# Attention and FFN on one core: maximum couples spaced within a run of score tiles, and an earlier split of the first half of the sums

## The chip, the cores and the metric

One NeuronCore of a Trainium2 chip runs the whole program. The metric is the device time of one execution in microseconds, as the median of several runs; the profile is of one execution by the hardware profiler.

## The reference, cut to what matters

```python
q, k, v = (split_heads(x @ w) for w in (w_q, w_k, w_v))     # x (4, 1024, 128), 16 heads of 64
attn = softmax(einsum('bnqd,bnkd->bnqk', q, k) * 64 ** -0.5)
o = einsum('bnqk,bnkd->bnqd', attn, v)                       # heads joined again to 1024
y = layernorm_affine(o @ w_proj + b_proj + x)
x = layernorm(x + y)
x = layernorm(x + (silu(x @ w_gate.T) * (x @ w_up.T)) @ w_down.T)   # weights are int / 127
```

## The kernel before

The attention goes over 32 pairs of heads (4 batches x 8 pairs), one after the other: three pairs written out, a loop of two pairs a turn, and the last pair by itself. Behind them come the norms and the feed-forward part in groups of 512 tokens. Each engine runs its own program in order; semaphores tie them together. In pair p three pairs are in work: the scores and the weighing of pair p, the projections and the row maxima of the next pair n = p + 1, and the division and output projection of the pairs before, q = p - 1 and r = p - 2.

TensorE's order in a pair sets the order of the rest. First the seam: keys of n into a ring slot (`project`, L737), queries of n, output projection of r (`project_o`, L838), values of n (`project_values`, L744). Then 16 steps. Before the change each step is a couple of maximum tiles of n (`max_tiles`, L781), which serve a stabilising maximum of each row, and a score tile of p (`score`, L801 and, for the subtraction of the maximum, L806). Behind steps 4, 8, 12 and 15 come the visits to the weighing: the four tiles named in `VISITS` are multiplied with the values (`weigh`, L819). So the score tiles go in runs: 0 to 4, 5 to 8, 9 to 12, 13 to 15. At step 8 the two halves of the sums of q are spread over the partitions (`spread_sum`, L830) and before tile 14 the maxima are turned (`turn_max`, L787).

PSUM is the tight store. A ring of two slots of two banks holds in turn K, O, V, the score tiles and SPREAD; a user of a slot waits until the one two before it has been read (`ring_free`). Three more banks, `side_bank`, take the couples: a couple fills two, and waits until the first maximum of the couple before has been taken (`row_max` of 2m - 1).

ScalarE takes the exponential of each score tile (L592) into eight slots of `probs`, keeps `k_hi`, `q_hi`, `v_slot`, and makes the high part of the sums (`split_sum`, L608). GpSimd adds the eight probability tiles of each half of a pair (7 + 7 adds, L480, into `prob_sum`). VectorE takes two maxima for a couple (L1012), the low parts `k_lo` (L1006) and `q_lo` (L1000), the low part of the sums (`split_sum`, L1034), the join of the maxima (L1022), `o_norm` (L1043) and the addition to `y_tok` (L1048). Score tile 0 of a pair needs the ring slot that the addition to `y_tok` reads.

Before the change VectorE ends a pair with the join, `o_norm` of q, and the split of the first half of p, which waits for ScalarE's split at the end of ScalarE's pair. The second half is split in the next pair, behind step 4. `norm_o`, the splits and GpSimd's adds all read two tensors of SBUF.

Of the kernel before, what the change touches and what calls it, by code (L numbers as in the profile page):

```python
# [16 lines left out]
def attention_ffn_program(nc, x, w_q, w_k, w_v, w_proj, b_proj, ln_gamma, ln_beta, w_gate, w_up, w_down, out):  # L17
# [35 lines left out]
    MAXJ = 2 * KT  # L53
    assert D == 128 and S == 1024 and DH * 2 == 128 and PB == 8

    with ExitStack() as ctx:
# [160 lines left out]
        LAST = PAIRS - 1  # L217

        VISITS = {4: (0, 1, 2, 3), 8: (4, 5, 6, 7), 12: (8, 9, 10, 11), 15: (12, 13, 14, 15)}
        SPREAD_AT = 8  # L220
        TURN_BEFORE = 14
        RING_USERS = ["K", "O", "V", "S0", "S1", "S2", "S3", "S4", "S5", "S6", "S7", "S8", "SPREAD", "S9", "S10", "S11",
# [2 lines left out]
        def ring_of(user):  # L225
            return ring_ps[RING_USERS.index(user) % 2]
# [307 lines left out]
        def _(act):  # L534
# [19 lines left out]
            def keep_q(n):  # L554

                act.wait_ge(q_proj, n.times(1, 1))
                act.activation(q_hi[n.parity][:, :], side, ACT.Copy, scale=Q_SCALE).then_inc(q_high, 1)
# [43 lines left out]
            def split_sum(q, c, last=False):  # L601

                act.wait_ge(summed, q.times(2 * ADDS, (c + 1) * ADDS))
                if last:
                    act.wait_ge(summed_late, (c + 1) * ADDS)
                if not q.begin:
                    act.wait_ge(sum_spread, q.times(1))
                act.activation(sum_split[:, 0, c, :, :], prob_sum[q.parity][:, c, :, :], ACT.Copy).then_inc(sum_high, 1)  # L608
# [27 lines left out]
            def pair(p, behind, last):  # L636
                n, q = p.step(1), p.step(-1)
                first = behind == 0
                if not last:
                    keep_k(n, ring_of("K"), first)  # L640
                    keep_q(n)
                    keep_v(n, ring_of("V"), first)
                for step in range(STEPS):
                    exp(p, step, first, last)
                    if step == 4 and behind:
                        split_sum(q, 1)
                    if step == SPREAD_AT and behind:
                        keep_sum(q, ring_of("SPREAD"), behind == 1)
                    if step == 8:
                        keep_o(p, 0, behind < 2)  # L650
                    if step == 11 and last:
                        first_norm(Pair(act, 0, 0))
                if not last:
                    split_sum(p, 0)
                    keep_max_rows(n)
                keep_o(p, 1, False)

# [9 lines left out]
            def first_norm(g):  # L667
                if not g.early:
                    act.wait_ge(r1_ready, g.times(1, -1))
                apply(g, 0, split_tiles(t_buf[g.parity]), split_tiles(y_tok[:, g.cols()]), t_ready)  # L670
# [41 lines left out]
        def _(pe):  # L712
# [57 lines left out]
            def max_tiles(n, m, first=False):  # L770

                qt, half = m // 2, m % 2
                if m == 0 and not first:
                    pe.wait_ge(q_low, n.times(1, 1))
                    pe.wait_ge(k_high, n.times(1, 1))
                if m == 1 and not first:
                    pe.wait_ge(m_rows, n.times(1))
                if m:
                    pe.wait_ge(row_max, n.times(2 * MAXJ, 2 * m - 1))
                for h in range(2):  # L780
                    mm = pe.matmul(side_bank[(2 * m + h) % 3], q_hi[n.parity][ROWS[h], qt * 128:(qt + 1) * 128],  # L781
                                   k_hi[n.parity][ROWS[h], half * 512:(half + 1) * 512], start=True, stop=True)
                mm.then_inc(max_scores, 1)
# [6 lines left out]
            def score(p, step, absent):  # L790

                s, c, kt = p.parity, step // KT, step % KT
                dst = ring_of(f"S{step}")
                keys, queries = slice(kt * 128, (kt + 1) * 128), slice(c * 512, (c + 1) * 512)
                ring_free(p, f"S{step}", absent)
                if step == 0:
                    pe.wait_ge(q_low, p.times(1, 1))
                    pe.wait_ge(k_low, p.times(1, 1))
                for t, (k, q) in enumerate(((k_hi, q_hi), (k_lo, q_hi), (k_hi, q_lo))):
                    for h in range(2):  # L800
                        pe.matmul(dst[:, h * 512:(h + 1) * 512], k[s][ROWS[h], keys], q[s][ROWS[h], queries],  # L801
                                  start=t == 0, stop=False)
                if step == 0:
                    pe.wait_ge(m_here[s], p.second(32, 32))
                for h in range(2):
                    mm = pe.matmul(dst[:, h * 512:(h + 1) * 512], ones[ROWS[h], :], m_tile[s][ROWS[h], queries],  # L806
                                   start=False, stop=True)
                mm.then_inc(scores, 1)
# [68 lines left out]
            def pair(p, behind, last):  # L877
                n, q, r = p.step(1), p.step(-1), p.step(-2)
                absent = (("K", "V") if last else ()) + (() if behind else ("SPREAD",)) + (() if behind == 2 else ("O",))
                if not last:  # L880
                    pe.wait_ge(w_here[n.parity], n.second(16, 16))
                    pe.wait_ge(x_here, n.batch(16, 16))
                    ring_free(p, "K", absent)
                    project(w_slot[n.parity], x_slot, 1, ring_of("K"), k_proj)
                    project_q(n)
                if behind == 2:
                    ring_free(p, "O", absent)
                    project_o(r, ring_of("O"))
                if not last:
                    ring_free(p, "V", absent)  # L890
                    project_values(w_slot[n.parity], x_slot, ring_of("V"))
                for step in range(STEPS):
                    if not last:
                        max_tiles(n, step)
                    score(p, step, absent)
                    if step == SPREAD_AT and behind:
                        ring_free(p, "SPREAD", absent)
                        spread_sum(q, ring_of("SPREAD"))
                    for old in VISITS.get(step, ()):
                        if old == TURN_BEFORE and not last:  # L900
                            turn_max(n)
                        weigh(p, old, behind == 0)
                if last:
                    project_o(q, side)
# [75 lines left out]
        def _(dve):  # L980
# [28 lines left out]
            def max_tiles(n, m):  # L1009
                dve.wait_ge(max_scores, n.times(MAXJ, m + 1))  # L1010
                for h in range(2):
                    dve.tensor_reduce(tile_max[:, h * KT + m // 2, m % 2:m % 2 + 1], side_bank[(2 * m + h) % 3], AX_X,  # L1012
                                      ALU.max).then_inc(row_max, 1)

            def join_max(n, first=False):

                dve.wait_ge(row_max, n.times(2 * MAXJ, 2 * MAXJ))
                if first:
                    dve.wait_ge(padded, 3)
                else:  # L1020
                    dve.wait_ge(m_turned, n.times(1))
                dve.tensor_reduce(max16[:, 0:2 * KT], tile_max[:, :, :], AX_X, ALU.max).then_inc(m_joined, 1)  # L1022

            def invert(q, first=False):

                dve.wait_ge(sum_t_here, q.times(32, 32))
                if not first:
                    dve.wait_ge(inv_in_dram, q.times(16))
                dve.reciprocal(inv_t[:, :, :], sum_t[:, :, :]).then_inc(inverted, 1)

            def split_sum(q, c):

                dve.wait_ge(sum_high, q.times(2, c + 1))
                dve.tensor_tensor(sum_split[:, 1, c, :, :], prob_sum[q.parity][:, c, :, :], sum_split[:, 0, c, :, :],  # L1034
                                  ALU.subtract).then_inc(sum_low, 1)
# [29 lines left out]
            def pair(p, behind, last):  # L1065
                n, q, r = p.step(1), p.step(-1), p.step(-2)

                part_k(n, ring_of("K"))
                part_q(n)
                if behind == 2:  # L1070
                    add_y(r, ring_of("O"))
                for m in range(MAXJ):
                    max_tiles(n, m)
                    if m == 4 and behind:
                        split_sum(q, 1)
                    if m == 10 and behind:
                        invert(q, behind == 1)
                join_max(n)
                if behind:
                    norm_o(q, behind == 1)  # L1080
                split_sum(p, 0)

            def last_pair(p):

# [169 lines left out]
```

## Time and profile before

| | |
|---|---|
| median of 3 runs | 1478.13 us (1473.93 to 1478.75) |
| the profiled execution | 1477.17 us, span 1475.4 us |
| busy: TensorE, VectorE, ScalarE, GpSimd | 1384.5, 1082.7, 812.6, 1197.6 us |
| one settled pair (703.64 to 744.81, from turn matmul to turn matmul) | 41.17 us |
| TensorE's granted clock, mean | 0.984 |

The times of rows count from the start of the span. TensorE's records overlap, since a matmul is pipelined and its end is modelled: distances from start to start are more telling than lengths. A row that ends in brackets names the idle time of the engine just before it and what ended it.

### The profile page before, as it was taken

The page shows a single profiled execution, that of the slowest core. Times are in us where ns is not written, and L with a number is a line of the kernel's source. Part 1 is how long each engine was busy: PE and PEld are TensorE (multiplying, and loading weights), DVE is VectorE, ACT ScalarE, POOL GpSimd, SP SyncE. Part 2 cuts the span into 40 slices and gives each one's busy share as a digit, 9 for nine tenths or more (in the row PEclk, how much of TensorE's full clock was granted, in tenths as well). Part 3 has the DMA queues.
Part 4 walks back from the last instruction along what each step waited for, and adds up shares of the span by engine and source line. Part 5 has one row for each costly group of instructions (what it writes and reads, how often), then busy time and mean ns, then how long its engine had stood idle before and what let it go on. Part 6 is the DMA issues. An engine that isn't in the chain of part 4 may idle for free.

```text
span 1475.4 us, 27411 instructions
## 1 busy us (share of the span) xinstructions
PE 1384.5 (94%) x9481; PEld 578.4 (39%) x9481; DVE 1082.7 (73%) x1575; ACT 812.6 (55%) x911; POOL 1197.6 (81%) x566
## 2 busy tenths in 40 slices
PE   4799999999999999999999999999999999998686
PEld 2233444344434444334444344434444444432454
DVE  5777777777878777777777777777787877775774
ACT  3355655555655555655655565555565555555344
POOL 5388889888888889988888888988888888997463
PEclk8799999999999999999999999999999999999799
DMA  4000000010000000000000000010000000000001
GB/s 140 7 9 23 23 23 23 17 34 22 8 22 22 22 22 22 22 29 22 13 16 22 22 22 22 22 34 17 22 8 22 22 22 22 17 17 18 0 22 36
DMA packets 43215, 34.14 MB, mean 23 GB/s; under 512 B 20784, under 2 KB 38320, under 8 KB 43184
## 3 DMA queue, kind: packets, MB, share of 16 engines
q1 hardware_dynamic: 41376, 31.39, 7.7%
q10 hardware_dynamic: 1808, 2.36, 0.5%
q8 instruction: 16, 0.26, 0.1%
q14 instruction: 15, 0.12, 0.0%
HBM read 22.81 MB, written 2.35 MB: 17 GB/s over the span
## 4 chain that ended last, share of the span: by engine, by line
PE 67%; DVE 18%; issue 10%; POOL 2%; ACT 2%; DMA 1%; DVEq 0%; ACTq 0%; POOLq 0%; SPq 0%
PE ps L819 27%; PE ps L801 17%; PE ps L781 9%; DVE tile_max L1012 8%; PE ps L806 5%; DVE sum_split L1034 4%; PE ps L737 3%; DVE y_tok L1048 2%; PE ps L830 2%; PE ps L838 2%; DVE k_lo L1006 1%; POOL rstd L501 1%; PE ps L944 1%; PE ps L935 1%; ACT x_split L663 1%
## 5 line engine op out<-in xcount | busy, mean ns | idle before, releaser
L480 POOL TENSOR_TENSOR prob_sum<-prob_sum,probs 128x1024 f32<-128x1024 f32 (+1 forms) x384 | 972.9, 2534 | 34.1 <-ACT probs L592 1.4
L1012 DVE TENSOR_REDUCE tile_max<-ps 128x1 f32<-128x512 f32 x1024 | 627.8, 679 | 267.4 <-PE ps L781 265.9
L592 ACT ACTIVATE probs<-ps 128x1024 f32<-128x1024 f32 x512 | 522.8, 1025 | 326.2 <-PE ps L806 319.4
L819 PE MATMUL ps<-probs,v_slot 128*64 128x512 f32 x2048 | 467.6, 597 | 0.0
L480 POOL TENSOR_TENSOR prob_sum<-probs 128x1024 f32<-128x1024 f32 (+1 forms) x64 | 149.4, 2334 | 169.4 <-ACT probs L592 169.4
L819 PEld LDWEIGHTS ps<-probs,v_slot 128*64 128x64 f32 x2048 | 141.7, 137 | 255.0 <-issue 217.3
L781 PE MATMUL ps<-k_hi,q_hi 64*128 64x512 f16 x1024 | 202.6, 392 | 15.5 <-DVE tile_max L1012 13.8
L801 PE MATMUL ps<-q_hi,k_hi 64*128 64x512 f16 x1024 | 195.7, 378 | 17.5 <-DVE y_tok L1048 16.6
L801 PE MATMUL ps<-q_lo,k_hi 64*128 64x512 f16 x1024 | 195.2, 377 | 0.0
L801 PE MATMUL ps<-q_hi,k_lo 64*128 64x512 f16 x1024 | 195.2, 377 | 0.0
L806 PE MATMUL ps<-m_tile,ones 64*128 64x512 f16 x1024 | 195.2, 377 | 0.0
L1034 DVE TENSOR_TENSOR sum_split<-prob_sum,sum_split 128x1024 f16<-128x1024 f32 x64 | 152.6, 2386 | 54.3 <-ACT sum_split L608 54.3
L781 PEld LDWEIGHTS ps<-k_hi,q_hi 64*128 64x128 f16 x1024 | 49.5, 93 | 252.9 <-DVE tile_max L1012 169.4
L599 ACT ACTIVATE o_raw<-ps 128x512 f32<-128x512 f32 x64 | 38.3, 598 | 122.0 <-PE ps L819 122.0
L1043 DVE TENSOR_TENSOR o_norm<-o_raw,row_inv 128x1024 f32<-128x1024 f32 x31 | 95.3, 3074 | 0.0
L737 PE MATMUL ps<-x_slot,w_slot 128*128 128x512 f16 x372 | 85.9, 381 | 0.3 <-ACT wd_t L632 0.3
L569 ACT ACTIVATE v_slot<-ps 128x1024 f32<-128x1024 f32 x32 | 32.8, 1024 | 79.1 <-PE ps L744 79.1
L806 PEld LDWEIGHTS ps<-m_tile,ones 64*128 64x128 f16 x1024 | 50.4, 94 | 60.5 <-issue 0.5
L801 PEld LDWEIGHTS ps<-q_lo,k_hi 64*128 64x128 f16 x1024 | 50.4, 94 | 60.5 <-issue 0.5
L801 PEld LDWEIGHTS ps<-q_hi,k_hi 64*128 64x128 f16 x1024 | 51.3, 94 | 43.9 <-issue 14.7
L838 PE MATMUL ps<-wp_slot,o_norm 128*128 128x128 f32 x496 | 62.3, 280 | 6.5 <-DVE o_norm L1043 6.2
L608 ACT ACTIVATE sum_split<-prob_sum 128x1024 f16<-128x1024 f32 x64 | 67.0, 1049 | 0.0
(92 smaller groups left out, 920.2 us busy)
## 6 DMA issues: line engine op xcount, KB each, us to landing
row_inv<-inv_dram SPq DMA_DIRECT2D x62, 256.0 KB, 3.8
w_slot<-w_split SPq DMA_DIRECT2D x31, 192.0 KB, 2.2
x_tok<-in_L_attn_x_dram SPq DMA_DIRECT2D x4, 512.0 KB, 14.1
x_slot<-x_split SPq DMA_DIRECT2D x4, 512.0 KB, 2.9
wp_slot<-in_L_attn_w_proj_dram SPq DMA_DIRECT2D x32, 64.0 KB, 2.1
out_dram<-x_split SPq DMA_DIRECT2D x8, 256.0 KB, 2.3
m_tile<-max_rows SPq DMA_DIRECT2D x64, 2.0 KB
sum_t<-row_sum SPq DMA_DIRECT2D x62, 4.0 KB, 2.0
```

What stands on the lines that cost most here:

```text
L480: pool.tensor_tensor(tot, a, probs[:, kt, heads, :], ALU.add).then_inc(summed, 1)
L592: act.activation(probs[:, step % KT, :, :], ring_of(f"S{step}").rearrange("p (h n) -> p h n", h=2), ACT.Exp).then_inc(exped, 1)
L608: act.activation(sum_split[:, 0, c, :, :], prob_sum[q.parity][:, c, :, :], ACT.Copy).then_inc(sum_high, 1)
L737: mm = pe.matmul(dst[:, c * 512:(c + 1) * 512], w[:, wp, :], x_hl[:, xp, c * 512:(c + 1) * 512], start=t == 0, stop=t == 2)
L781: mm = pe.matmul(side_bank[(2 * m + h) % 3], q_hi[n.parity][ROWS[h], qt * 128:(qt + 1) * 128], k_hi[n.parity][ROWS[h], half * 512:(half + ...
L801: pe.matmul(dst[:, h * 512:(h + 1) * 512], k[s][ROWS[h], keys], q[s][ROWS[h], queries], start=t == 0, stop=False)
L806: mm = pe.matmul(dst[:, h * 512:(h + 1) * 512], ones[ROWS[h], :], m_tile[s][ROWS[h], queries], start=False, stop=True)
L819: mm = pe.matmul(o_ps[ROWS[h], :], v_slot[p.parity][:, kt, ROWS[h]], probs[:, kt, h, :], start=kt == 0, stop=kt == KT - 1)
L838: mm = pe.matmul(dst[:, t * D:(t + 1) * D], o_norm[:, t * 128:(t + 1) * 128], wp_slot[q.parity][:, :], start=True, stop=True)
L1012: dve.tensor_reduce(tile_max[:, h * KT + m // 2, m % 2:m % 2 + 1], side_bank[(2 * m + h) % 3], AX_X, ALU.max).then_inc(row_max, 1)
L1034: dve.tensor_tensor(sum_split[:, 1, c, :, :], prob_sum[q.parity][:, c, :, :], sum_split[:, 0, c, :, :], ALU.subtract).then_inc(sum_low, 1)
L1043: dve.tensor_tensor(o_norm[:, :], o_raw[r.parity][:, :], row_inv[:, :], ALU.mult).then_inc(o_normed, 1)
```

## The change

`MAX_AHEAD` and `MAX_BEHIND` say at which step TensorE issues which couple. In each run of score tiles one step has no couple ahead of it (steps 3, 7, 11 and 15), and the last couple of the run comes behind the run's last score tile, ahead of the weighing. VectorE takes the maxima in the same order as before. The split of the first half of the sums moves on both engines: on ScalarE from behind step 15 to behind the exponential of step 12, on VectorE from behind `norm_o` to behind the maxima of couple 12.

```diff
         VISITS = {4: (0, 1, 2, 3), 8: (4, 5, 6, 7), 12: (8, 9, 10, 11), 15: (12, 13, 14, 15)}
+        MAX_AHEAD = {0: 0, 1: 1, 2: 2, 4: 3, 5: 5, 6: 6, 8: 7, 9: 9, 10: 10, 12: 11, 13: 13, 14: 14}
+        MAX_BEHIND = {4: 4, 8: 8, 12: 12, 15: 15}
...
@@ ScalarE, pair
                     if step == 11 and last:
                         first_norm(Pair(act, 0, 0))
+                    if step == 12 and not last:
+                        split_sum(p, 0)
                 if not last:
-                    split_sum(p, 0)
                     keep_max_rows(n)
                 keep_o(p, 1, False)
...
@@ TensorE, pair
                 for step in range(STEPS):
-                    if not last:
-                        max_tiles(n, step)
+                    if step in MAX_AHEAD and not last:
+                        max_tiles(n, MAX_AHEAD[step])
                     score(p, step, absent)
+                    if step in MAX_BEHIND and not last:
+                        max_tiles(n, MAX_BEHIND[step])
...
@@ VectorE, pair
                     if m == 10 and behind:
                         invert(q, behind == 1)
+                    if m == 12:
+                        split_sum(p, 0)
                 join_max(n)
                 if behind:
                     norm_o(q, behind == 1)
-                split_sum(p, 0)
```

## Rows read from the trace of the kernel before

**Rows 1.** The page: busy time, share of the span, instructions.
```profile
PE 1384.5 (94%) x9481; PEld 578.4 (39%) x9481; DVE 1082.7 (73%) x1575; ACT 812.6 (55%) x911; POOL 1197.6 (81%) x566
```

**Rows 2.** TensorE's waits: us in total, times, longest us.
```profile
PE ps L801 <- DVE y_tok L1048: 16.6, 29, 2.4
PE ps L781 <- DVE tile_max L1012: 13.8, 15, 1.7
PE ps L744 <- DVE k_lo L1006: 11.2, 30, 1.6
```

**Rows 3.** Timeline, TensorE, seam of a settled pair: start us, us, engine, line, what.
```profile
705.51 2.76 PE L737 MATMUL ps<-x_slot,w_slot 128*128 128x512 f16 x12
...
712.66 0.39 PE L801 MATMUL ps<-q_hi,k_hi 64*128 64x512 f16 x2 [0.42 <-DVE y_tok L1048]
```

**Rows 4.** Timeline, VectorE, the same pair.
```profile
705.84 3.37 DVE L1034 TENSOR_TENSOR sum_split<-prob_sum,sum_split 128x1024 f16<-128x1024 f32 x1
709.13 1.21 DVE L1006 SCALAR_TENSOR_TENSOR k_lo<-ps,k_hi 128x1024 f16<-128x1024 f32 x1
...
720.47 1.41 DVE L1034 TENSOR_TENSOR sum_split<-prob_sum,sum_split 128x1024 f16<-128x1024 f32 x1 [1.64 <-ACT sum_split L608]
722.30 4.87 DVE L1012 TENSOR_REDUCE tile_max<-ps 128x1 f32<-128x512 f32 x8 [0.41 <-PE ps L781]
...
743.63 0.19 DVE L1022 TENSOR_REDUCE max<-tile_max 128x16 f16<-128x32 f32 x1
```

**Rows 5.** Timeline, ScalarE, the same pair.
```profile
707.02 1.02 ACT L563 ACTIVATE k_hi<-ps 128x1024 f16<-128x1024 f32 x1 [0.79 <-PE ps L737]
...
719.39 1.05 ACT L608 ACTIVATE sum_split<-prob_sum 128x1024 f16<-128x1024 f32 x1
723.24 1.02 ACT L592 ACTIVATE probs<-ps 128x1024 f32<-128x1024 f32 x1 [2.80 <-PE ps L806]
...
740.85 1.02 ACT L592 ACTIVATE probs<-ps 128x1024 f32<-128x1024 f32 x1 [3.74 <-PE ps L806]
```

**Rows 6.** Timeline, GpSimd, three adds of the same pair.
```profile
704.91 3.21 POOL L480 TENSOR_TENSOR prob_sum<-prob_sum,probs 128x1024 f32<-128x1024 f32 x1
...
718.43 2.37 POOL L480 TENSOR_TENSOR prob_sum<-prob_sum,probs 128x1024 f32<-128x1024 f32 x1
...
736.21 2.36 POOL L480 TENSOR_TENSOR prob_sum<-prob_sum,probs 128x1024 f32<-128x1024 f32 x1
```

**Rows 7.** Timeline, TensorE and VectorE, seam between pairs 1 and 2.
```profile
130.29 2.76 PE L737 MATMUL ps<-x_slot,w_slot 128*128 128x512 f16 x12
...
136.55 0.39 PE L801 MATMUL ps<-q_hi,k_hi 64*128 64x512 f16 x2
...
132.85 1.22 DVE L1006 SCALAR_TENSOR_TENSOR k_lo<-ps,k_hi 128x1024 f16<-128x1024 f32 x1 [0.63 <-ACT k_hi L563]
```

**Rows 8.** Timeline, TensorE, runs of score tiles of the settled pair.
```profile
721.86 0.39 PE L781 MATMUL ps<-k_hi,q_hi 64*128 64x512 f16 x2
722.09 0.38 PE L801 MATMUL ps<-q_hi,k_hi 64*128 64x512 f16 x2
...
723.04 0.39 PE L781 MATMUL ps<-k_hi,q_hi 64*128 64x512 f16 x2
...
731.03 0.39 PE L781 MATMUL ps<-k_hi,q_hi 64*128 64x512 f16 x2
...
735.89 3.65 PE L819 MATMUL ps<-probs,v_slot 128*64 128x512 f32 x16
739.48 0.39 PE L781 MATMUL ps<-k_hi,q_hi 64*128 64x512 f16 x2
```

**Rows 9.** Timeline, TensorE, the last pair, which has no couples.
```profile
1328.35 0.43 PE L801 MATMUL ps<-q_hi,k_hi 64*128 64x512 f16 x2 [2.36 <-DVE y_tok L1048]
...
1338.48 0.39 PE L801 MATMUL ps<-q_hi,k_hi 64*128 64x512 f16 x2
...
1340.64 0.39 PE L801 MATMUL ps<-q_hi,k_hi 64*128 64x512 f16 x2 [0.26 <-ACT probs L592]
```

More of the change, by code:

```diff
@@ L219, in attention_ffn_program @@
         VISITS = {4: (0, 1, 2, 3), 8: (4, 5, 6, 7), 12: (8, 9, 10, 11), 15: (12, 13, 14, 15)}
+        MAX_AHEAD = {0: 0, 1: 1, 2: 2, 4: 3, 5: 5, 6: 6, 8: 7, 9: 9, 10: 10, 12: 11, 13: 13, 14: 14}
+        MAX_BEHIND = {4: 4, 8: 8, 12: 12, 15: 15}
+        assert sorted([*MAX_AHEAD.values(), *MAX_BEHIND.values()]) == list(range(MAXJ))
         SPREAD_AT = 8
```

## The prediction

> **What bounds the kernel now.** I read the page first. TensorE is busy 94% of the span [rows 1], so the question is where the rest goes and whether the edit touches it. The list of TensorE's waits comes next. Three releasers in it lie inside the loop over the pairs: VectorE's `y_tok` add (16.6 us), a couple's maximum (13.8 us) and VectorE's `k_lo` (11.2 us) [rows 2]. All are VectorE, though VectorE is far from busy all the time: what counts is when it is late. These idle times understate the loss, since a matmul's modelled end lies behind the start of the next, so below I measure from start to start.
>
> The timeline of one pair shows the two places. The first is the seam between two pairs. TensorE begins the next pair's projections at 705.51 and its score tile 0 only at 712.66, after a wait for `y_tok` [rows 3]; the wait for `k_lo` lies between, ahead of the projection of values. On VectorE, `k_lo` starts at 709.13, exactly when the split of the first half (705.84, 3.37 us) is over, although ScalarE had `k_hi` ready at 707.02 + 1.02 = 708.04; `q_lo` and `y_tok` stand behind it in the queue [rows 4, 5]. So the split at the end of a pair is what is late at the seam. The second place is the run of score tiles. Neighbouring couples start at 721.86 and 723.04, 1.18 us apart [rows 8], while the matmuls between them need less: a pair of matmuls takes 0.217 us (the couple to the score, 721.86 to 722.09, is that plus a 0.01 start), and a couple with its score is five of them, 1.085. The chain is couple, 0.44 us to the first maximum (721.86 to 722.30), one reduction (4.87 / 8 = 0.61), and the wake-up of TensorE, for a couple waits for the first maximum of the couple before [rows 4, 8].
>
> **The change, part one: the split leaves the seam.** Removed from VectorE's queue between `o_norm` and `k_lo`: one instruction of 3.37 us, 1.21 of it work (the size of `k_lo`) and the rest a wait for GpSimd. What the seam is without it is seen in this same trace: between pairs 1 and 2 the `o_norm` before it was short, VectorE was idle for 0.63 us until ScalarE delivered `k_hi`, and TensorE went from the first projection at 130.29 to score 0 at 136.55, 6.26 us. In a settled pair it is 705.51 to 712.66, 7.15 us [rows 3, 7]. The difference is 0.89 us. The starts of the pairs show the drift into the settled state by pair 5, so 26 seams give 26 x 0.89 = 23.1. Ahead of the last pair TensorE waits 2.36 us for the add [rows 9]; there `y_tok` could follow the projection at once, and I take 1.1 of it. The bounds for all seams: only the `k_lo` wait goes, 11.2; or both waits go whole, 16.6 + 11.2 = 27.8 [rows 2].
>
> What is late next at the seam is ScalarE's `k_hi`, `q_hi` chain, which the seam at 130 already contains, so I claim nothing beyond it.
>
> **Part two: where the split goes.** ScalarE's half (1.05 us) moves from behind exponential 15 to behind exponential 12. There ScalarE is idle 3.74 us before exponential 13 while TensorE weighs [rows 5], so it is covered; the add at 736.21 is the second of the second half, so the first half has been summed by then and it waits for nothing new [rows 6]. VectorE's half then stands between the maxima of couples 12 and 13. Queued behind it: couple 13's maximum, for which couple 14 on TensorE waits. Cover is the visit that weighs tiles 8 to 11.
>
> Step by step on the shown pair: the third run would begin at 730.98 (0.05 earlier by part three); score 12 starts 3.64 later at 734.62; its exponential 1.15 later (722.09 to 723.24 for score 5), 735.77 to 736.79; ScalarE's split follows at 736.7, to 737.74; VectorE asks at 737.77. At that time GpSimd is in the add that started at 736.21 and ends at 738.57 [rows 5, 6, 8]. Two rows say what then happens. The second half's split asked at 720.47 during the add 718.43 to 720.80 and ended at 721.88, 1.08 behind the add. The one at 705.84 asked during the add 704.91 to 708.12 and ended at 709.21, 1.09 behind it [rows 4, 6]. So the moved split would end at 738.57 + 1.08 = 739.65. Couple 13 starts at 739.30 (couple 12 at +4.51, a pair of matmuls, and 3.59 of weighing, as now from 735.89 to 739.48) and is ready to be reduced at 739.74 [rows 8]. The split is over 0.09 us ahead: price nothing. Without that cover each microsecond goes into couple 14 one for one.
>
> The Trainium skill, SBUF — State Buffer, section Who interferes with whom, has the rule for this: a VectorE instruction with two SBUF inputs and a GpSimd instruction that reads SBUF exclude each other for a whole instruction, and issue order decides who is blocked. Taken literally the split would run whole after the add, 738.57 + 1.21 = 739.78, 0.04 behind the couple instead of 0.09 ahead, 1 us over 31 pairs; the two rows above end a little sooner than that.
>
> GpSimd's add after a blocked one is stretched to 3.21 as now at 704.91 [rows 6]. The number of such meetings (one `o_norm`, two splits a pair) stays, and GpSimd's adds end 3 us and more ahead of what next needs them, so I add nothing.
>
> **Part three: the couples.** No instruction is added; four couples a run become the same four, with two score tiles back to back in each run and the last couple behind its score. Two limits set a run. A couple follows the one before by at least 1.18. A score tile writes into the ring slot of the one two before, so it waits for that one's exponential: start to exponential 1.15, exponential 1.02, wake-up 0.06, so 2.23; in the last pair, without couples, it is 1340.64 - 1338.48 = 2.16 [rows 5, 8, 9]. Run of tiles 5 to 8, from couple 5: score 5 at 0.23, couple 6 at 1.18, score 6 at 1.41, score 7 at 0.23 + 2.23 = 2.46, couple 7 at 3.33, score 8 at 1.41 + 2.23 = 3.64, couple 8 at 4.51, next work at 4.73. Now the next work starts 4.76 after couple 5, so 0.03 is won. So removing a couple from between two scores mostly turns one wait into the other. The same sums give 0.02 for tiles 0 to 4, 0.13 for 9 to 12 (now 735.89 - 731.03 = 4.86, with the reciprocal between its maxima) and 0.01 for 13 to 15. That is 0.19 a pair, with 2.16 it would be 0.37; four of eleven couple waits fewer with no exponential in the way is 0.5. I take 0.2 a pair, 6.2 over 31 pairs, since the middle of the kernel has 1.15 and not the last pair's shorter start; bounds 0 and 15.5.
>
> Couple 15 now stands behind score 15. It starts at 739.30 + 3.33 = 742.63, its two maxima end 0.44 + 1.24 later at 744.31, the join of 0.19 [rows 4] at about 744.55, and the turn matmul would be due at 742.85 + 1.79 = 744.64, half of the 3.59 for two weighed tiles. With a wake-up of 0.06 it comes out even; I take 0.05 a pair lost, 1.5 in all, bound 0.1 (3.1).
>
> **The sum** against the profiled execution's own 1477.2 us (span 1475.4 and 1.8 around it): 23.1 + 1.1 + 6.2 - 1.5 = 28.9, so 1448. The median of the runs is 1478.1, 1 us above that execution, so no correction. Bounds: least 11.2 + 0 - 3.1 = 8.1, so 1469; most 27.8 + 15.5 = 43.3, so 1434.
>
> **Rivals.** *The split misses its add* (slower). If VectorE asks after 738.57, the next add is let in first, 2.43 later, and the split ends at 742.08 instead of 739.65. Couple 13's maximum and with it couple 14 are 2.3 us late in each pair, 31 x 2.3 = 71, so 1519. It decides at 0.80 us: that much later must the request be, or the train of adds earlier, for all pairs to lose. For it: the place is set by a phase and not by a wait. Against: adds and exponentials both start from the pair's first scores, and the phase of the two shown splits repeats in each pair. The Trainium skill's rule above, that issue order decides, is this rival's rule; the rows bear out the lock, and only the 0.8 us keeps it away.
>
> *The exponentials bite harder.* If the two adjacent scores wait another 0.1 a run, part three costs 4 x 0.1 - 0.2 = 0.2 a pair in place of winning 0.2: 12.4 more, 1460. For it: ScalarE's start after a score is 1.15 here and, by the 2.16 of the last pair, 1.08 there, so it varies by what ScalarE has to wait for, and nothing excludes more. Against: the 2.16 and 2.23 already lie close together.
>
> *The seam gives nothing.* `o_norm` now starts later, behind couple 15's maximum at 744.6, and may be the next late one. It lasts at most 3.4 and ends by 748.1; the projection that needs it begins at 746.5 + 12 x 0.217 = 749.1, so 1 us is spare, which speaks against. If it came true, the seam would keep its length and 1477 - 6 + 1.5 = 1473 would be left, no change that can be told.
>
> **How the numbers follow.** A difference below 0.3% (4.4 us) can't be told from none: the three runs spread over that much. Forecast 0.72 (1448, own range 1437 to 1458), exponentials 0.15 (1460), nothing at the seam 0.05 (1473), missed add 0.08 (1519). Faster is the first two, 0.87; same 0.05; slower 0.08. From 1435 (nearly the most by the bounds) to 1466, which takes in the second case and most of the way to the least gain, about 0.85 of the chance lies.
>
> **What would show it.** First projection to score 0 near 6.3 instead of 7.15, no wait for `k_lo`; VectorE idle before `k_lo`. The split at step 12 lasting about 1.9 us and couple 13's maximum on time; a split of over 3 us there, with waits of a couple for maxima of 1 us or more, is the missed add. In the runs, waits of scores for exponentials that weren't there before, and runs shorter by 0.01 to 0.15. The forecast is wrong if the time between two turn matmuls isn't near 40.1 instead of 41.2.

## The result

The changed kernel takes 1464.1 us in the median of six runs (1463.5 to 1468.7), the kernel before 1477.1 us beside it: a ratio of 0.9916, 95% interval 0.9899 to 0.9934. It is faster by 13 us, 0.8% by that ratio. The sum in the prediction forecast 29 us, so the direction was right and the size was more than twice too large. The profiled execution's span is 1461.7 us.

Two rows of the page after, and the second as it was before (PEld is the loading of weights into TensorE):

```profile
L1040 DVE TENSOR_TENSOR sum_split<-prob_sum,sum_split 128x1024 f16<-128x1024 f32 x64 | 104.9, 1640 | 38.4 <-ACT sum_split L611 38.4
...
L805 PEld LDWEIGHTS ps<-q_hi,k_hi 64*128 64x128 f16 x1024 | 50.5, 93 | 132.1 <-ACT probs L595 111.6
...
L801 PEld LDWEIGHTS ps<-q_hi,k_hi 64*128 64x128 f16 x1024 | 51.3, 94 | 43.9 <-issue 14.7
```

The splits last 1640 ns in the mean, not 2386: the wait for GpSimd in them is mostly gone. The second row is the bad news. The weight loads at the head of a score tile now stand idle 132.1 us in front, 111.6 of it for exponentials. Before the change it was 43.9 us, and the list of waits put 7.1 of it down to exponentials. At the seam TensorE's waits are these:

```profile
PE ps L805 <- DVE y_tok L1054: 4.8, 15, 1.3
PE ps L748 <- DVE k_lo L1012: 3.8, 3, 1.6
```

The two waits of the seam fell from 16.6 and 11.2 us to 4.8 and 3.8 [rows 2].

The seam and the moved split, in the timeline of an even settled pair (TensorE, then VectorE, then the add on GpSimd that the split meets):

```profile
619.38 2.76 PE L741 MATMUL ps<-x_slot,w_slot 128*128 128x512 f16 x12
...
625.65 0.39 PE L805 MATMUL ps<-q_hi,k_hi 64*128 64x512 f16 x2
...
621.94 1.22 DVE L1012 SCALAR_TENSOR_TENSOR k_lo<-ps,k_hi 128x1024 f16<-128x1024 f32 x1 [1.83 <-ACT k_hi L566]
...
650.94 1.71 DVE L1040 TENSOR_TENSOR sum_split<-prob_sum,sum_split 128x1024 f16<-128x1024 f32 x1 [0.58 <-ACT sum_split L611]
652.99 2.48 DVE L1018 TENSOR_REDUCE tile_max<-ps 128x1 f32<-128x512 f32 x4 [0.34 <-PE ps L785]
...
649.19 2.38 POOL L483 TENSOR_TENSOR prob_sum<-prob_sum,probs 128x1024 f32<-128x1024 f32 x1
```

From the first projection to score 0 it is 625.65 - 619.38 = 6.27 us, where it was 7.15 [rows 3]; the seam between pairs 1 and 2 had promised 6.26 [rows 7]. VectorE is idle 1.83 us before `k_lo`. The moved split was asked during the add 649.19 to 651.57 and ended at 652.65, 1.08 behind it, and couple 13's maximum came 0.34 us later, on time. So the first two parts went by the forecast. The loss is in the runs of score tiles. Tiles 5 to 8 take 4.82 us in the even pair and 4.99 in the odd one, where they took 4.76. First where that run begins and ends in the even pair, then the odd pair (TensorE, then the exponentials):

```profile
634.91 0.39 PE L785 MATMUL ps<-k_hi,q_hi 64*128 64x512 f16 x2
...
639.73 1.05 PE L834 MATMUL ps<-sum_split,ones 128*64 128x512 f16 x8
...
675.67 0.39 PE L785 MATMUL ps<-k_hi,q_hi 64*128 64x512 f16 x2
675.90 0.38 PE L805 MATMUL ps<-q_hi,k_hi 64*128 64x512 f16 x2
...
677.08 0.38 PE L805 MATMUL ps<-q_hi,k_hi 64*128 64x512 f16 x2
...
678.20 0.39 PE L805 MATMUL ps<-q_hi,k_hi 64*128 64x512 f16 x2
...
679.48 0.39 PE L805 MATMUL ps<-q_hi,k_hi 64*128 64x512 f16 x2
...
680.35 0.38 PE L785 MATMUL ps<-k_hi,q_hi 64*128 64x512 f16 x2
680.66 1.05 PE L834 MATMUL ps<-sum_split,ones 128*64 128x512 f16 x8
...
677.12 1.02 ACT L595 ACTIVATE probs<-ps 128x1024 f32<-128x1024 f32 x1 [3.02 <-PE ps L810]
```

In the odd pair score 7 comes 2.30 after score 5 and score 8 2.40 after score 6; the exponential of score 5 starts 1.22 after it. And from the last couple to the next work it is 0.31, not the 0.22 of a pair of matmuls.

### The profile page after: what moved, and what is told of

Its sections match the earlier page's. It is cut to its first block, busy times and chain, and to the rows that moved or that the text cites. A ratio compares the mean times of both kernels' runs of the same rounds, so it can differ in the third digit from the quotient of the medians.

```text
span 1461.7 us, 27411 instructions
## 1 busy us (share of the span) xinstructions
PE 1387.7 (95%) x9481; PEld 562.5 (38%) x9481; DVE 1052.7 (72%) x1575; ACT 810.7 (55%) x911; POOL 1198.2 (82%) x566
## 4 chain that ended last, share of the span: by engine, by line
PE 81%; DVE 9%; ACT 4%; issue 3%; POOL 2%; DMA 1%; DVEq 0%; ACTq 0%; POOLq 0%; SPq 0%
PE ps L823 30%; PE ps L805 24%; PE ps L785 9%; PE ps L810 7%; PE ps L741 4%; DVE y_tok L1054 3%; PE ps L842 2%; PE ps L834 2%; DVE k_lo L1012 1%; ACT probs L595 1%; ACT k_hi L566 1%; DVE q_lo L1006 1%; DVE tile_max L1018 1%; PE ps L950 1%; POOL rstd L504 1%
## 5 line engine op out<-in xcount | busy, mean ns | idle before, releaser
L1018 DVE TENSOR_REDUCE tile_max<-ps 128x1 f32<-128x512 f32 x1024 | 643.8, 684 | 240.9 <-PE ps L785 238.0
L595 ACT ACTIVATE probs<-ps 128x1024 f32<-128x1024 f32 x512 | 517.2, 1024 | 284.2 <-PE ps L810 274.5
L823 PEld LDWEIGHTS ps<-probs,v_slot 128*64 128x64 f32 x2048 | 135.6, 136 | 240.3 <-issue 195.6
L785 PE MATMUL ps<-k_hi,q_hi 64*128 64x512 f16 x1024 | 200.2, 387 | 14.8 <-DVE tile_max L1018 14.4
L1040 DVE TENSOR_TENSOR sum_split<-prob_sum,sum_split 128x1024 f16<-128x1024 f32 x64 | 104.9, 1640 | 38.4 <-ACT sum_split L611 38.4
L805 PEld LDWEIGHTS ps<-q_hi,k_hi 64*128 64x128 f16 x1024 | 50.5, 93 | 132.1 <-ACT probs L595 111.6
L1049 DVE TENSOR_TENSOR o_norm<-o_raw,row_inv 128x1024 f32<-128x1024 f32 x31 | 86.8, 2801 | 0.0
L1012 DVE SCALAR_TENSOR_TENSOR k_lo<-ps,k_hi 128x1024 f16<-128x1024 f32 x32 | 39.2, 1224 | 64.4 <-ACT k_hi L566 64.4
```

The lines of the kernel that those rows point to most:

```text
L595: act.activation(probs[:, step % KT, :, :], ring_of(f"S{step}").rearrange("p (h n) -> p h n", h=2), ACT.Exp).then_inc(exped, 1)
L823: mm = pe.matmul(o_ps[ROWS[h], :], v_slot[p.parity][:, kt, ROWS[h]], probs[:, kt, h, :], start=kt == 0, stop=kt == KT - 1)
L1012: dve.scalar_tensor_tensor(out=k_lo[n.parity][:, :], in0=src, scalar=1 / W_SCALE, in1=k_hi[n.parity][:, :], op0=ALU.mult, op1=ALU.subtract ...
L1049: dve.tensor_tensor(o_norm[:, :], o_raw[r.parity][:, :], row_inv[:, :], ALU.mult).then_inc(o_normed, 1)
```

## The experiments

All of them were timed beside the kernel before, whose median over these runs was 1477.3 to 1477.7 us.

**One part alone, the split.** The couples are put back as they were.

```diff
-                    if step in MAX_AHEAD and not last:
-                        max_tiles(n, MAX_AHEAD[step])
+                    if not last:
+                        max_tiles(n, step)
                     score(p, step, absent)
-                    if step in MAX_BEHIND and not last:
-                        max_tiles(n, MAX_BEHIND[step])
```

> The earlier split alone, with the couples as before the change. Theory (the split gained about 0.8 us at each seam, and the spaced couples cost 0.17 us in an even and 0.43 us in an odd settled pair): 9 us below the changed kernel, about 1455 us, with pairs of about 40.3 us. Rival one (the prediction's own sum, in which the spaced couples win some 5 us): 5 us above the changed kernel, about 1469 us. Rival two (the seam only passed its wait on, and the spaced couples are what gained): about the kernel before, 1477 us.

Measured: 1452.8 us (1450.5 to 1456.8), ratio 0.9839 (0.9818 to 0.9861). The theory's number holds to 2 us, both rivals fall. The split alone wins 24.6 us, where the prediction's seams had 23.1 + 1.1; the spaced couples then cost 11.3. Two settled pairs, from turn matmul to turn matmul, after and with the split alone (windows: stretch, length, then busy time and instructions of each engine, granted clock, DMA share, GB/s):

```profile
617.42:657.96 40.54, 40.43 (x288) 15.87 (x288) 30.12 (x41) 23.62 (x25) 35.35 (x15) 1.00 0.10 33
657.96:698.89 40.93, 40.52 (x287) 15.88 (x286) 30.03 (x41) 23.62 (x25) 35.69 (x15) 1.00 0.07 20
```

```profile
613.50:653.79 40.29, 40.19 (x288) 16.41 (x286) 28.13 (x41) 23.77 (x25) 35.66 (x15) 1.00 0.10 33
653.79:694.27 40.48, 40.19 (x288) 16.48 (x285) 28.10 (x41) 23.74 (x25) 35.39 (x15) 1.00 0.07 20
```

The spaced couples add 0.25 us to an even pair and 0.45 to an odd one, at the same clock. The 27 pairs from the fifth turn matmul to the last lose 9.2 us that way, of 10.8 between the two profiled spans (1461.7 and 1451.0). Another 1.1 us is lost ahead of the last pair. There nothing stands between the last visit and the output projection, which has to wait for `o_norm`: in the changed kernel VectorE begins it at 1309.46, behind the late couple 15, and it takes 3.07 us.

```profile
1312.63 2.02 PE L842 MATMUL ps<-wp_slot,o_norm 128*128 128x128 f32 x16 [1.01 <-issue]
```

That is the mechanism of the prediction's third rival, at the one seam without a projection to cover it.

**The other part alone, the spacing.** The split goes back to the end of the pair on both engines.

```diff
@@ ScalarE, pair
-                    if step == 12 and not last:
-                        split_sum(p, 0)
                 if not last:
+                    split_sum(p, 0)
                     keep_max_rows(n)
@@ VectorE, pair
-                    if m == 12:
-                        split_sum(p, 0)
                 join_max(n)
                 if behind:
                     norm_o(q, behind == 1)
+                split_sum(p, 0)
```

> The spaced couples alone, with the split of the first half left at the end of the pair. Theory (the spacing costs 0.3 us a pair by itself, and it also makes the queue that ends in the split begin 0.8 us later, since the last couple is behind its score): slower than the kernel before, between 1486 us (the runs alone) and 1500 us (the seam 0.8 us later too). Rival (the spacing wins some 5 us, as predicted): 1472 us.

Measured: 1477.6 us (1475.4 to 1479.8), ratio 1.0003 (0.9992 to 1.0014). Neither held. Alone, the spacing costs nothing and wins nothing, though it costs 11 us on top of the other part. The two parts don't add up, so my theory lacked something. Its profile says what (windows of two settled pairs, then VectorE at the end of the first):

```profile
624.18:665.05 40.87, 40.42 (x287) 15.89 (x286) 30.54 (x41) 23.67 (x26) 35.35 (x15) 1.00 0.10 33
665.05:706.53 41.48, 40.70 (x288) 15.91 (x286) 30.61 (x41) 23.67 (x26) 35.64 (x15) 1.00 0.08 20
...
664.83 2.18 DVE L1048 TENSOR_TENSOR o_norm<-o_raw,row_inv 128x1024 f32<-128x1024 f32 x1
666.93 3.36 DVE L1039 TENSOR_TENSOR sum_split<-prob_sum,sum_split 128x1024 f16<-128x1024 f32 x1
```

The two pairs last 82.35 us together; in the kernel before the shown pair and the next last 41.17 and 41.23, which is 82.40. `o_norm` starts 0.11 after the start of the join (664.72), which is about a microsecond later behind score 0 than in the kernel before, but it lasts 2.18 us and not 3.22: in both kernels it ends 1.08 us behind the add that GpSimd is in. The later start is swallowed by the wait for GpSimd. This says that in the kernel before it is GpSimd that sets a pair's length:

```profile
716.00 2.35 POOL L480 TENSOR_TENSOR prob_sum<-probs 128x1024 f32<-128x1024 f32 x1 [4.59 <-ACT probs L592]
...
745.95 3.21 POOL L480 TENSOR_TENSOR prob_sum<-prob_sum,probs 128x1024 f32<-128x1024 f32 x1
...
746.88 3.37 DVE L1034 TENSOR_TENSOR sum_split<-prob_sum,sum_split 128x1024 f16<-128x1024 f32 x1
```

These are rows of the kernel before. Its first add starts 3.34 us after score 0 (712.66 to 716.00), adds follow one another to 749.16, the split ends 1.09 behind that at 750.25, and `k_lo`, `q_lo`, `y_tok` lead to the next score 0 some 3.6 us later: 3.3 + 33.2 + 1.1 + 3.6 = 41.2, the length of a pair. These distances follow one another from a score 0 to the next, so they must add up to a pair; what the rows tell is that GpSimd's adds begin 0.08 us after one another's ends, that the split ends 1.09 us behind one of them, and that `k_lo` begins as the split ends. Past its second score tile TensorE's runs are not on that ring; the seam takes up what they save or lose. That was the new theory, and the next two runs test it.

**A longer run, in the kernel before and with the split alone.** Two more pairs of matmuls in score tile 15, 0.43 us a pair.

```diff
+                for again in range(2 if step == 15 else 0):
+                    for h in range(2):
+                        pe.matmul(dst[:, h * 512:(h + 1) * 512], k_hi[s][ROWS[h], keys], q_hi[s][ROWS[h], queries],
+                                  start=True, stop=True)
                 for t, (k, q) in enumerate(((k_hi, q_hi), (k_lo, q_hi), (k_hi, q_lo))):
```

> The kernel before, with the first product of score tile 15 taken three times over (two more pairs of matmuls, 0.43 us of TensorE in each of 32 pairs, 14 us in all; the output stays the same). Theory (in the kernel before, a pair's length is set by GpSimd's row of adds, for which the split at the seam has to wait, and TensorE's runs have slack at the seam): no change, 1477 us within 3 us, and the seam shorter by what the run is longer. Rival (TensorE's order sets the length of a pair there too): 1491 us.

> The earlier split alone, with the same two more pairs of matmuls in score tile 15. Theory (once the split has left the seam nothing absorbs the length of a run): 13 to 14 us above the earlier split alone, about 1466 us. Rival (there is as much slack as before): 1453 us.

Measured: the kernel before with the longer run 1477.6 us (1474.7 to 1480.9), ratio 1.0005 (0.9992 to 1.0017); the split alone with it 1467.2 (1464.2 to 1468.1), which is 14.4 above the split alone. The same matmuls are free in the one and cost their whole 14 us in the other. In the kernel before with the longer run the seams are 6.70 and 6.75 us, 0.45 shorter than without it, as the theory had said. No run made GpSimd's adds longer or shorter: that they are the long part of the ring is read from the rows. Windows of the kernel before with the longer run, and of the split alone with it:

```profile
624.63:665.79 41.16, 40.68 (x292) 16.63 (x289) 31.13 (x41) 23.64 (x26) 35.64 (x15) 1.00 0.11 32
665.79:707.00 41.21, 40.62 (x291) 16.72 (x289) 30.98 (x41) 23.65 (x26) 35.36 (x15) 1.00 0.07 20
```

```profile
620.98:661.70 40.72, 40.62 (x291) 16.62 (x289) 28.12 (x41) 23.78 (x25) 35.66 (x15) 1.00 0.11 33
661.70:702.62 40.92, 40.63 (x291) 16.69 (x289) 28.07 (x41) 23.73 (x25) 35.37 (x15) 1.00 0.08 20
```

Pairs of 41.2 us stay as they are; pairs of 40.29 and 40.48 grow by 0.43 and 0.44.

**What limits the spaced runs.** In the changed kernel, and with the split alone, ScalarE waits for the score tile last.

```diff
             def exp(p, step, first, last):
-                act.wait_ge(scores, p.times(STEPS, step + 1))
                 old = step - RING
...
+                act.wait_ge(scores, p.times(STEPS, step + 1))
                 act.activation(probs[:, step % KT, :, :], ring_of(f"S{step}").rearrange("p (h n) -> p h n", h=2),
```

> The changed kernel, but ScalarE waits for the score tile after its two older conditions instead of ahead of them, so that nothing stands between the tile's arrival and the exponential. Theory (the two sequencer instructions behind the score's wait, 0.08 us in even and 0.16 us in odd pairs, are part of the ring that limits the spaced runs): exponentials start 1.07 to 1.08 us after their scores everywhere, score to the score after next 2.15 instead of 2.22 and 2.31 us, and about 0.3 us a pair less, some 1455 us. Rival (the exponential isn't what limits the runs, the couples or the step into the weighing are): 1464 us, no change.

> The earlier split with the couples as before, and the score waited for last on ScalarE. Theory (with a couple ahead of each score the distance of couples, 1.19 us, is what limits a run, and the exponential isn't in the way): the same as the earlier split alone within 2 us, about 1455 us. Rival (the exponential limits those runs too): about 0.3 us a pair less, 1446 us.

Measured: the changed kernel with it 1449.5 us (1448.1 to 1452.6), ratio 0.9816 (0.9797 to 0.9835); the split alone with it 1451.6 (1450.3 to 1456.4), ratio 0.9830 (0.9811 to 0.9849), as the split alone. So the exponentials are what the spaced runs wait for, and the unspaced ones don't. What stood between tile and exponential is seen in the chain that ended last in the changed kernel, at the odd pair shown above, just ahead of the exponential at 677.12: two instructions of ScalarE's sequencer, from the lines of the two older conditions (the name ends in q).

```profile
676.97 0.04 ACTq L593
...
677.04 0.04 ACTq L594
```

Tiles 5 to 8 of an odd pair with the score waited for last (TensorE, then ScalarE), and two pairs of that run:

```profile
674.11 0.39 PE L785 MATMUL ps<-k_hi,q_hi 64*128 64x512 f16 x2
674.34 0.38 PE L805 MATMUL ps<-q_hi,k_hi 64*128 64x512 f16 x2
...
676.48 0.39 PE L805 MATMUL ps<-q_hi,k_hi 64*128 64x512 f16 x2
...
678.85 1.05 PE L834 MATMUL ps<-sum_split,ones 128*64 128x512 f16 x8
...
675.40 1.02 ACT L595 ACTIVATE probs<-ps 128x1024 f32<-128x1024 f32 x1 [3.02 <-PE ps L810]
...
616.38:656.60 40.22, 40.16 (x287) 15.92 (x286) 30.91 (x41) 23.66 (x25) 35.51 (x15) 1.00 0.10 33
656.60:696.92 40.32, 40.08 (x288) 15.95 (x286) 30.80 (x41) 23.64 (x25) 35.50 (x15) 1.00 0.08 20
```

The exponential starts 1.06 after its score, not 1.22; score 7 comes 2.14 after score 5, not 2.30; the run lasts 4.74, not 4.99. It won 14.6 us, 5 more than I expected: I had only the difference from the unspaced runs in mind, and with the exponentials prompt the spacing wins a little, 40.27 us a pair against 40.39 of the split alone. In the medians that is 3 us, with ranges that overlap. This version has the lowest median of all that ran, 1.8% below the kernel before.

The order helps in the loop alone. In pairs 1 and 2, which are written out, and in the last pair it does the opposite: with the score named last the exponentials start 1.15 to 1.21 us after their scores, where the changed kernel has 1.07 to 1.12 (tile 12 of the last pair, later in both, left out), and the four runs of pair 2 take 18.96 us instead of 18.64. In the loop the counts waited for are computed in registers, in the pairs written out they are constants. Why the order tells the other way there was not tried.

**The next late thing at the seam.** On top of that version the values are projected ahead of the output projection, and O and V change places in the ring.

```diff
-        RING_USERS = ["K", "O", "V", "S0", ...]
+        RING_USERS = ["K", "V", "O", "S0", ...]
...
@@ TensorE, pair
+                if not last:
+                    ring_free(p, "V", absent)
+                    project_values(w_slot[n.parity], x_slot, ring_of("V"))
                 if behind == 2:
                     ring_free(p, "O", absent)
                     project_o(r, ring_of("O"))
-                if not last:
-                    ring_free(p, "V", absent)
-                    project_values(w_slot[n.parity], x_slot, ring_of("V"))
```

> The changed kernel with the score waited for last on ScalarE, and the values of the next pair projected ahead of the output projection, the users O and V of the ring changing places, so that score tile 0 waits for the values being kept and no longer for the addition to y_tok. Theory (what is left late at the seam is that addition, 0.23 us in even and 0.43 us in odd pairs): about 10 us less than the kernel with the score waited for last, 1440 us. Rival (another wait takes its place at score tile 0, the values being kept, or at score tile 1, the addition): 1449 us.

Measured: 1472.9 us (1471.7 to 1476.3), ratio 0.9974 (0.9962 to 0.9986): 23 us worse than without it. The theory was right about score 0 and wrong about the whole; the wait went to a place that neither side had named, couple 1 (TensorE, then VectorE):

```profile
631.48 0.39 PE L785 MATMUL ps<-k_hi,q_hi 64*128 64x512 f16 x2
631.71 0.38 PE L805 MATMUL ps<-q_hi,k_hi 64*128 64x512 f16 x2
...
633.64 0.39 PE L785 MATMUL ps<-k_hi,q_hi 64*128 64x512 f16 x2 [0.90 <-DVE tile_max L1018]
...
631.76 1.23 DVE L1054 TENSOR_TENSOR y_tok<-ps,y_tok 128x1024 f32 x1 [1.09 <-PE ps L842]
632.90 3.67 DVE L1018 TENSOR_REDUCE tile_max<-ps 128x1 f32<-128x512 f32 x6
```

Score 0 follows couple 0 at once. But `y_tok` now waits 1.09 us for the later output projection, and couple 0's maxima stand behind it in VectorE's queue, so couple 1 is late.

**The missed add, brought about.** The split alone, with four more pairs of matmuls in score tile 12 (the same edit as above, with `4 if step == 12`), so that VectorE asks just after an add has begun.

> The earlier split alone, with the first product of score tile 12 taken five times over (four more pairs of matmuls, 0.87 us a pair), so that VectorE asks for the split just after GpSimd's next add has begun. Theory (an add that has begun is let through whole, and then couple 14 waits for what stands behind the split): 0.87 and another 1.3 us a pair, 69 us in all, about 1522 us, with the split at step 12 lasting over 3 us. Rival (the two engines share and nothing is missed): 0.87 us a pair alone, 27 us, 1480 us.

Measured: 1513.0 us (1512.3 to 1516.3), ratio 1.0245 (1.0226 to 1.0264), 60 us above the split alone, where the theory said 69 and its rival 27. VectorE, then the add, then TensorE's couple 14:

```profile
675.23 3.14 DVE L1042 TENSOR_TENSOR sum_split<-prob_sum,sum_split 128x1024 f16<-128x1024 f32 x1 [2.51 <-ACT sum_split L611]
678.29 3.67 DVE L1020 TENSOR_REDUCE tile_max<-ps 128x1 f32<-128x512 f32 x6
...
674.93 2.36 POOL L483 TENSOR_TENSOR prob_sum<-prob_sum,probs 128x1024 f32<-128x1024 f32 x1
...
679.02 0.39 PE L785 MATMUL ps<-k_hi,q_hi 64*128 64x512 f16 x2 [1.15 <-DVE tile_max L1020]
```

The split asks 0.30 us after the add began, ends at 678.37, 1.08 behind the add's end at 677.29, and couple 14 waits 1.15 us. The lock and its price are as the prediction's first rival had them; in the change itself that case did not come about.

## Why the prediction was right and wrong

**Part one, the seam: right, and close in part by luck.** Forecast 24.2 us; the split alone won 24.6. The seam between pairs 1 and 2 gave the settled length to 0.01 us in even pairs. In odd pairs the seam went from 7.21 to 6.45, less than the 0.89 taken for all. By the profiled executions the 27 pairs from the fifth turn matmul on won 22.0 us, where the prediction had 23.1 for 26, and the seam ahead of the last pair 1.4 and not 1.1; another 1.2 us came behind it, in the last pair and what follows, which no term named.

**Part two, the place of the split: right.** It ended 1.08 behind the add that was running, as forecast, and nothing waited for it. The request came 0.63 us ahead of the add's end in an even pair and 0.45 in an odd one, where 0.80 was forecast, so the rival was nearer than it looked. With score tile 12 made 0.87 us longer a pair is 2.15 us longer, of which 0.87 is the added matmuls; the rival had 2.3. The rule of the Trainium skill, SBUF — State Buffer, section Who interferes with whom, that the two engines exclude each other for a whole instruction by issue order, agrees with all of these rows; a blocked split ended 1.08 or 1.09 us behind the add, a little less than its own 1.21.

**Part three, the couples: wrong, and nearly all of the miss.** Forecast 6.2 - 1.5 = 4.7 us won; lost 11.3. The 16.0 between them is the 15.9 by which the whole was off. The mechanism was named, "removing a couple from between two scores mostly turns one wait into the other", and two terms of the sum were mis-sized. First, "couple 8 at 4.51, next work at 4.73" gave the step from the last pair of matmuls of a run to the next work 0.22; after, it is 0.31 (680.35 to 680.66), and it was 0.31 in the kernel before as well, between the last pair of score 8 and the spreading:

```profile
726.31 0.38 PE L806 MATMUL ps<-m_tile,ones 64*128 64x512 f16 x2
726.62 1.05 PE L830 MATMUL ps<-sum_split,ones 128*64 128x512 f16 x8
```

Since 4.76, the length before, contains it and 4.73 doesn't, 0.09 a run was counted as won, 0.36 a pair. With it the forecast 0.19 won becomes 0.17 lost, which is what the four runs of an even pair lost: 18.79 us before, 18.96 after. Second, "2.23" from one score to the score after next was read in an even pair. In the first two runs of an odd pair, tiles 0 to 8, it is 2.29 to 2.32 and once 2.40, in the other two as in an even pair; its four runs take 19.25 us, 0.46 more than before. That the start of the exponential is the cause, and not the couples, is shown by the run in which the score is waited for last: its settled pairs take 18.64 us in the four runs, 0.15 less than before. The changed kernel's own pair 2, where the exponentials start 1.07 to 1.12 us after their scores, has the same 18.64. The 1.5 us for couple 15 held: behind the turn matmul the weighing is 0.08 us late in every other pair (698.89 to 698.97), about 1.2 us in all.

The second rival was this mechanism, at 0.4 us a pair worse than forecast, 1460, with 0.15 as its chance. It deserved more: two limits that lie within 0.1 us of the pace leave nothing to win by moving from one to the other, and the kernel before had the rows that could have told it: in the odd pair next to the one read, score 5 starts at 763.31 and its exponential at 764.53, 1.22 later and not 1.15. The result, 1464.1, lies inside 1435 to 1466 because that range was drawn past this rival.

**What the sum could not have said.** It added the runs to the seam as if each counted in the kernel before. There the ring from score 0 over GpSimd's adds, the blocked split and `y_tok` back to score 0 set the pair, and the runs had slack: the spacing alone changed nothing and 14 us of added matmuls changed nothing. Only when the split has left the ring do the runs count. That a wait of TensorE at the seam is also slack for what TensorE does elsewhere was not in the prediction. It is not what made the sum wrong, since the change itself breaks the ring.

Of its signs, VectorE idle before `k_lo` and the seam near 6.3 came true, the split took 1.5 to 1.7 us where 1.9 was forecast, and waits of scores for exponentials appeared, but the runs were longer and not shorter. A pair was 40.7 us in the mean and not near 40.1, which the prediction had named as the sign that it is wrong.

Open: why the step from a run into the next work takes 0.31 us was not tried.

## What to carry to other kernels

Before counting what an edit saves on an engine, find the ring that sets the period, by adding a known amount of work to that engine: if nothing changes, savings there are worth nothing until the ring is broken, and costs there are hidden just as long. When two lengths are compared, begin and end both at the same instructions, so that a fixed step at the border stands in both. And where an engine waits for several things in a loop, look in the trace at what its sequencer does between the arrival that comes last and the work: the order of the waits can move that away, and can also do the opposite, as in the pairs written out here.

## What the runs showed that was not expected

The order of three waits on ScalarE, of which two were long fulfilled, was worth 14.6 us of 1464: in the settled pairs most exponentials started 1.15 to 1.23 us after their scores with the newest condition first, and 1.06 to 1.08 with it last; in the pairs written out it was the other way round. And an instruction on VectorE that is blocked by GpSimd absorbs its own lateness: `o_norm` asked about 1 us later behind score 0 and ended at the same time, 2.18 us long and not 3.22.
